# The last low-part product of the second dispatch loop read over 112 rows instead of 48

## The diff under test

The low part's product for the tail takes 112 rows of both operands. VectorE writes these rows of `sT_lo` (the low part of both copies of the tail) before the change too, and the weights are those that the product of the high part reads. The result gains the term low by low.

```diff
                         a = slice(2 * P + j * P, 2 * P + j * P + P)
                         pe.matmul(to, sT_hi[1][0:TAIL2, i % 2, a], w1[0:TAIL2, bass.ds(e + GU1 + D, D)],
                                   start=False, stop=False)
-                        last = pe.matmul(to, sT_lo[1][0:TAIL, i % 2, a], w1[0:TAIL, bass.ds(e + GU1 + D, D)],
+                        last = pe.matmul(to, sT_lo[1][0:TAIL2, i % 2, a], w1[0:TAIL2, bass.ds(e + GU1 + D, D)],
                                          start=False, stop=True)
                 last.then_inc(spa["y"], 1)
```

## What the kernel has to compute

```python
def _silu_mul(gu, inter):
    return jax.nn.silu(gu[:, :inter]) * gu[:, inter:]
...
def step(acc, ew):
    w_gu, w_d, cw = ew
    h = _silu_mul(x @ w_gu.T, I)              # I = 176
    return (acc + h @ w_d.T * cw[:, None], None)
...
sparse, _ = jax.lax.scan(step, acc0, (expert_gate_up, expert_down, combine.T))
```

## The kernel as it stood

| what | before |
|---|---|
| device time, median | 809.14 us |
| the profiled execution | 810.04 us, span 808.2 us |
| mean granted clock of TensorE | 0.844 of full speed |
| TensorE busy | 631.4 us, 78% of the span |
| VectorE, ScalarE, GpSimd busy | 61%, 40%, 39% |
| share of TensorE in the chain that ended last | 52% |
| second dispatch loop, first input transposes to last down product | about 568 to 770 us |
| products of the changed line (L1733) | 80, from 583.2 to 769.2 us, median 380 ns each |
| products of the line before it (L1731), over 112 rows | 80, median 282 ns each |
| weight load of L1733, of L1731 | median 183 ns, 189 ns |

### One profiled run, no edit

How to read it: one execution, slowest core, us unless ns; L and a number is a source line. 1 busy time by engine, 2 the same in 40 slices (tenths; PEclk the granted TensorE clock), 3 DMA queues, 4 the chain that set the end, 5 groups by cost and what they waited for, 6 DMA issues and landing times.

```text
span 808.2 us, 13342 instructions
## 1 busy us (share of the span) xinstructions
PE 631.4 (78%) x3494; PEld 513.3 (64%) x3494; DVE 489.8 (61%) x1663; ACT 320.9 (40%) x724; POOL 311.7 (39%) x377
## 2 busy tenths in 40 slices
PE   3969998876488881479874699997799999999800
PEld 2535654555388871359763478886688888888600
DVE  4656777675454553976676787767455455545338
ACT  2645665322154540235331445444244444444300
POOL 3233336535244555531145787100044344334400
PEclk9865998668598995589876789999799999999855
DMA  7662001001365443600013357323133433333167
GB/s 258 213 209 75 21 2 41 34 34 68 114 183 161 146 122 130 221 27 2 8 45 119 126 165 226 103 65 88 41 107 115 121 112 114 119 115 108 59 253 285
DMA packets 57638, 91.97 MB, mean 114 GB/s; under 512 B 9184, under 2 KB 39840, under 8 KB 57568
## 3 DMA queue, kind: packets, MB, share of 16 engines
q1 hardware_dynamic: 46816, 61.35, 25.0%
q0 software_dynamic: 10752, 29.77, 10.1%
HBM read 54.90 MB, written 36.18 MB: 113 GB/s over the span
## 4 chain that ended last, share of the span: by engine, by line
PE 52%; DVE 18%; issue 11%; POOL 8%; DMA 5%; ACT 3%; SPq 2%; POOLq 0%; DVEq 0%; ACTq 0%
PE pair_bank L1416 6%; PE gu_bank L1416 5%; DVE x L1310 5%; PE gu_bank L1417 5%; PE gu_bank L1418 5%; PE pair_bank L1417 4%; PE pair_bank L1418 4%; PE bank L1678 3%; PE pair_bank L1733 3%; PE bank L1416 3%; PE bank L1417 3%; PE bank L1418 3%; POOL rstd L555 2%; PE bank L1746 2%; DMA xs<-x_rows 2%
## 5 line engine op out<-in xcount | busy, mean ns | idle before, releaser
L607 POOL DMA_INDIRECT y_rows<-ysb,dst x128 | 122.7, 959 | 245.5 <-ACT ysb L772 222.6
L584 POOL DMA_INDIRECT x_rows<-xn,xidx x96 | 101.2, 1054 | 33.2 <-issue 27.0
L1263 DVE TENSOR_TENSOR sT_lo<-bank,sT_hi 128x512 fp32r<-128x512 f32 (+1 forms) x64 | 37.9, 592 | 104.6 <-ACT sT_hi L779 104.4
L1416 PE MATMUL gu_bank<-w,sx_hi 128*128 x256 | 86.3, 337 | 1.5 <-DVE hs L1258 0.9
L1418 PE MATMUL gu_bank<-w,sx_lo 128*128 x256 | 80.5, 314 | 0.0
L1417 PE MATMUL gu_bank<-w,sx_hi 128*128 x256 | 80.4, 314 | 0.0
L555 POOL TENSOR_TENSOR rstd<-ve,mhalf 128x1 f32<-128x1 f32 x64 | 34.7, 550 | 103.1 <-DVE ve L907 103.1
L772 ACT ACTIVATE ysb<-pair_bank 128x512 f32<-128x512 f32 x64 | 38.2, 597 | 85.9 <-PE pair_bank L1733 58.7
L765 ACT ACTIVATE sgs<-gu_bank 128x352 f32<-128x352 f32 (+1 forms) x64 | 27.8, 434 | 74.1 <-PE gu_bank L1418 73.4
L1310 DVE SCALAR_TENSOR_TENSOR x<-yg,wj,x 128x256 f32<-128x256 f32 x96 | 42.1, 512 | 24.4 <-DMA yg<-y_rows 24.4
L1416 PE MATMUL pair_bank<-w,sT_hi 128*128 x128 | 44.0, 344 | 13.3 <-issue 7.5
(11 more groups left out here) (274 smaller groups left out, 1795.4 us busy)
## 6 DMA issues: line engine op xcount, KB each, us to landing
xs<-x_rows SPq DMA_DIRECT2D x128, 132.0 KB, 2.2
yg<-y_rows SPq DMA_DIRECT2D x24, 512.0 KB, 7.4
w_raw<-ffn_w SPq DMA_DIRECT2D x17, 384.0 KB, 3.8
raw<-ffn_w SPq DMA_DIRECT2D x22, 256.0 KB, 3.0
x_rows<-zeros SPq DMA_DIRECT2D x2, 2112.0 KB, 13.7
sh_raw<-ffn_w SPq DMA_DIRECT2D x6, 384.0 KB, 5.9
x<-x_in SPq DMA_DIRECT2D x4, 512.0 KB, 7.9
y_rows<-ysb,dst POOLq DMA_INDIRECT x128
```

What stands on the lines that cost most here:

```text
L584: pool.indirect_dma_start(x_rows[n], bass.IndirectOffsetOnAxis(ap=xidx[n][:, b, j:j + 1], axis=0), xn[n][:, b, :], None).then_inc(sent_ok[ ...
L607: pool.indirect_dma_start(y_rows[n], bass.IndirectOffsetOnAxis(ap=dst[:, s:s + 1], axis=0), ysb[n][:, i % 2, j * D:j * D + D], None).then_ ...
L1263: dve.tensor_tensor(sT_lo[n][:, i % 2, :], bank[4 + i % 2][:, 0:NH[n]], sT_hi[n][:, i % 2, :].bitcast(F32), ALU.subtract).then_inc(spa["hT ...
L1416: pe.matmul(to, w[0], xv[0], start=start, stop=False)
```

## Expected

TensorE, busy 40.00 of 40 us in the second loop, was taken to set the time. Removing 0.72 us a pair gives 27.4 us over 38 pairs, plus 2 us for the last two: 29.4 us, so 779.7 us (range 777 to 785).

## Timing with the edit

New time over old: 0.9579, so faster.

The kernel takes 776.16 us (median of 4 runs, 773.88 to 788.14) against 809.43 us before: a ratio of 0.9579, 95% interval 0.9553 to 0.9605. Medians here are of all runs of a kernel, while ratios leave out the slow ones, those over 1.5% above its fastest. The profiled execution has a span of 772.1 us, from 808.2 us, 36.1 us less.

The account below looks back on a forecast made before the run.

Parts of the forecast that it names:

- 0.19 + 0.19 + 0.19 + 0.15 = 0.72 us a pair: Second loop: all four steps between products of over 64 rows and 48 rows go, taking a pair from 4.70 to 3.98 us.
- a mechanism for the step: Second loop: a weight load hidden between products of over 64 rows is laid bare at each step to 48 rows and back.
- the time in front of the loop was taken as fixed: Stages before the second loop: no term given; all 29.4 us saved come from the loop's pairs.
- 3.98 us a pair, 27.4 us over 38 pairs: Second loop at full clock: a pair falls from 4.70 to 3.98 us, giving 27.4 us over 38 pairs.
- the low part ready 0.8 us early: Second loop: low part done at 642.99 us, down products start at 643.82 us; those 0.8 us of slack stay.
- 2 us for the last steps: Last two pairs of the second loop, at half clock: the same four steps are 0.3 us rather than 0.19, saving another 2 us.
- The strongest way to no gain: Second loop: the 0.31 us belongs to place or operand, not row count; time stays about 809 us; chance of same 0.025.

## Review

### Why the prediction was right in direction and off in size

The forecast was 779.7 us (777 to 785); measured were 776.16 us, 0.84 us below the range.

**The main cause, as forecast.** In the second loop TensorE is the limit (busy 40.00 of 40 us at full clock), and for each pair of token tiles it stepped four times between products that read more than 64 rows and ones that read 48. Each step cost 0.19 us (0.15 us into the transposes) on top of the 0.12 us of a product. With 112 rows everywhere the steps are gone and the loop takes 173.3 us instead of 201.5 us, 28.2 us less. What shows it: with 64 rows instead of 48 the loop takes 201.6 us, with 65 rows 173.6 us; and with the two 48-row products of a pair side by side, two steps instead of four, a pair takes 4.36 us, between 4.70 us with four and 4.08 us with none. There the second 48-row product costs 0.12 us and the 112-row one behind it 0.31 us. The forecast put the removed cost at 0.19 + 0.19 + 0.19 + 0.15 = 0.72 us a pair, and the chain shows each of the four terms gone to the hundredth.

The forecast named a mechanism for the step: the weight load, otherwise hidden behind the matmul before, is laid bare. The timeline of the kernel before agrees:

```profile
640.34 0.28 PE L1418 MATMUL pair_bank<-w,sT_lo 128*128 x1
640.34 0.19 PEld L1731 LDWEIGHTS pair_bank<-w,sT_hi 112*128 112x128 f32 x1
...
640.46 0.28 PE L1731 MATMUL pair_bank<-w,sT_hi 112*128 x1
640.67 0.18 PEld L1733 LDWEIGHTS pair_bank<-w,sT_lo 48*128 48x128 f32 x1
640.67 0.38 PE L1733 MATMUL pair_bank<-w,sT_lo 48*128 x1
```

The load of a 112-row product (L1731) starts with the matmul before it; that of the 48-row product (L1733) starts 0.21 us after the matmul before it, together with its own matmul. The step costs about what a load takes: 0.19 us where a load takes 0.18 to 0.19 us, and 0.30 us in the last steps of the kernel before, at 1.2 GHz, where the 48-row load takes 0.29 us. The chain there:

```profile
761.50 0.21 PE pair_bank L1731
761.71 0.51 PE pair_bank L1733
762.22 0.51 PE pair_bank L1416
```

What holds the load back is not shown. The Trainium skill, "TensorEngine Tiling (Array Packing)", section "Tiling Modes", lists a mode of 128 rows and one of 64, among others, and says under "Key Properties" that "Changing tiling mode (not just tile) drains the TensorE". The boundary between 64 and 65 rows and the cost on both sides of a short product agree with that; that it is a drain of the array no row here shows.

**The step that failed: the time in front of the loop was taken as fixed.** The forecast subtracted the gain from 809.14 us and gave the stages ahead no term and no width. In the two profiled executions the loop starts at 568.3 and 560.2 us, 8.1 us apart, with the same instructions ahead. This is not the change's doing: the kernel before, profiled again, started its loop at 559.8 us. The start goes with the granted clock between 50 and 150 us (0.72 and 0.86 in the first profile of before, 0.94 and 0.80 in that of after). The first four runs of the kernel before lay within 1.2 us of each other and hid how much this part can move: fourteen later ones spread over 36 us, with a median of 805.79 us. The medians moved by 33.3 us (809.43 to 776.16 us), of which the loop accounts for 28.2 us by the profiles. These 28.2 us alone, taken from 809.14 us, would have given 780.9 us, inside the range.

**A term that was too large: 3.98 us a pair, 27.4 us over 38 pairs.** The part of the loop up to its last gate or up product, which holds 37 pairs' down products, gave 23.1 us, since a pair takes 4.08 us. The forecast looked at VectorE, ScalarE and GpSimd and found slack (the low part ready 0.8 us early, which was right), but not at TensorE's own sequencer. It reads two weight addresses from a table for each pair, after the gate and up products, and computes the addresses of the down products after that. In the kernel before the first three down products of a pair cost 0.36 us in every step; after, they cost 0.46 us in the mean, with the first of them up to 0.24 us late. With all tiles of the second loop reading the first expert's weights at a fixed address, and no table reads, they cost 0.36 us again, a pair takes 3.985 us, the forecast value, and the loop 168.6 us. That the removed waits had covered this work is the reading that fits; whether the table reads or the address computations cost more is open.

**A term that was too small: 2 us for the last steps.** The last three pairs' down products took 8.1 us instead of 13.2 us, 5.1 us less. The forecast left these steps at half clock, and the granted clock stayed at 1.00 there instead of 0.64. The other profiles show the same split. Where products of 64 or 48 rows stand between longer ones, this stretch took 11.6 to 13.2 us at a granted clock of 0.64 to 0.77 (four profiles, the kernel before twice); where none do, 7.9 to 8.1 us at 1.00 (four profiles, the kernel after twice). The stretch in the second profile of the kernel before and of the kernel after (length, busy and count of TensorE, weight load, VectorE, ScalarE, GpSimd, granted clock, DMA share, GB/s):

```profile
747.60:759.80 12.20, 9.15 (x39) 6.28 (x37) 2.07 (x4) 2.86 (x6) 4.81 (x5) 0.72 0.19 65
```

```profile
728.90:737.00 8.10, 4.98 (x38) 4.29 (x37) 2.07 (x4) 2.64 (x5) 4.66 (x5) 1.00 0.24 82
```

Against the second profile of the kernel before (12.1 us) the gain is 4.0 us rather than 5.1. So the kept clock goes with the change; why is open, and it is not that TensorE had more to do there, since it was busy 10.20 of 13.20 us before and 5.01 of 8.10 us after.

The sum of the profiled executions: 8.1 + 23.1 + 5.1 - 0.2 = 36.1 us, where 29.4 us were forecast. The misses in the loop, -4.3 and +3.1 us, nearly cancel, and that is luck. One pair of tiles, 0.7 us, stands on different sides of the two splits; with it counted as in the forecast they are -3.6 and +2.4 us. The 8.1 us in front of the loop, of which no step of the argument knew, are the larger miss.

The strongest way to no gain, that the cost belongs to the place or the operand and not to the row count, is refuted by the kernel before with 65 rows instead of 48: same place and same operand, and with 64 rows the cost stays while with one row more it goes.

### What to carry to other kernels

Look for products of 64 rows or fewer between products of more: two products of few rows among the ten down products of a pair cost 0.72 of 4.70 us here (15%), of which the change gave back 0.62 us. Pad such a product to the class of its neighbours when rows that add nothing (or, as here, only a negligible term) are already in place; where they are not, put the short ones side by side. When waits vanish from a full engine, ask what its sequencer did meanwhile. Judge a change by the stretch it acts on: the rest of this kernel moves by more, from run to run, than many changes are worth.

### What was not expected of the hardware

- A matmul over 65 rows costs the same 0.12 us of the chain as one over 112 or 128, at 256 columns and full clock. One over 64 or 48 rows costs 0.31 us behind a longer one, and so does the longer one behind it; one over 48 rows behind another of 48 costs 0.12 us.
- TensorE's sequencer can set the pace even where TensorE shows as busy 40.00 of 40 us: the profile's end of a matmul is modelled, and first down products that come up to 0.24 us late do not appear as idle time. One table read took 0.30 us on the sequencer, and the address work behind it 0.15 us.
- With identical instructions, the granted clock of the first 150 us differed between executions (0.50 to 0.94 between 50 and 100 us), and with it the time at which the second loop was reached (559.8 to 588.9 us).
- Over the down products of the last three pairs TensorE lost the full clock in the four executions with short products between long ones, and kept it in the four without, although the profile shows it busy longer in the first kind (10.20 of 13.20 us against 5.01 of 8.10 us).
